# The second norm of the routing stage on ScalarE, its weight and bias on transposed rows, and an expert choice that lags one turn more

**Profiler page.** One profiled execution on the slowest core, in us unless ns is written; L12 is line 12 of the kernel. 1 busy time (PEld: TensorE's weight loads), 2 busy tenths in 40 slices (PEclk: granted clock), 3 DMA queues, 4 the chain that ended last, 5 costly groups with the idle time before them and its releaser, 6 DMA issues. The chain is left out here.

```text
span 2922.8 us, 37176 instructions
## 1 busy us (share of the span) xinstructions
PE 2541.8 (87%) x13866; PEld 1570.0 (54%) x13866; DVE 1381.8 (47%) x2470; ACT 938.9 (32%) x1366; POOL 664.6 (23%) x739
## 2 busy tenths in 40 slices
PE   4887778656886499999999999979868999999999
PEld 3787678545554356656656656655323444444444
DVE  5356446454776244444444444254574434444343
ACT  1333333333321333434434434143232222222222
POOL 0145215544433222222232222110230000000000
PEclk8888878766887699999999999989989999999999
DMA  4002000112201344443543443231340000000000
GB/s 151 0 15 72 29 15 0 58 46 71 87 30 58 142 119 100 137 118 98 158 100 105 142 106 98 79 116 62 126 173 1 29 30 20 10 29 30 29 15 15
DMA packets 75391, 206.02 MB, mean 70 GB/s; under 512 B 16283, under 2 KB 16667, under 8 KB 69146
## 3 DMA queue, kind: packets, MB, share of 16 engines
q1 hardware_dynamic: 55322, 168.87, 16.1%
q0 software_dynamic: 19968, 35.77, 6.2%
HBM read 152.07 MB, written 58.87 MB: 72 GB/s over the span
## 5 line engine op out<-in xcount | busy, mean ns | idle before, releaser
L368 PE MATMUL psP<-m_xT_hi,w_hi 128*128 128x320 f16 x1024 | 307.4, 300 | 1.6 <-DVE m_xT_lo L1755 1.6
L369 PE MATMUL psP<-m_xT_hi,w_lo 128*128 128x320 f16 x1024 | 307.4, 300 | 0.0
L370 PE MATMUL psP<-m_xT_lo,w_hi 128*128 128x320 f16 x1024 | 307.4, 300 | 0.0
L1378 ACT ACTIVATE e_act<-psP,bin_col 128x512 f32<-128x512 f32 x128 | 88.0, 687 | 503.1 <-DVE e_dec L2016 278.5
L368 PE MATMUL psS<-w_hi,m_hT_hi 128*128 128x512 f16 x640 | 242.9, 380 | 0.0
L370 PE MATMUL psS<-w_lo,m_hT_hi 128*128 128x512 f16 x640 | 242.9, 380 | 0.0
L369 PE MATMUL psS<-w_hi,m_hT_lo 128*128 128x512 f16 x640 | 242.9, 380 | 0.0
L1763 DVE SCALAR_TENSOR_TENSOR w_lo<-w_raw,w_hi 128x512 f16<-128x512 f32 x128 | 88.6, 692 | 264.7 <-ACT w_hi L1256 264.7
L368 PE MATMUL psP<-e_xT_hi,win_hi 128*128 128x512 f16 x512 | 196.3, 383 | 6.5 <-issue 6.3
L368 PE MATMUL psS<-wout_hi,e_mT_hi 128*128 128x512 f16 x512 | 195.1, 381 | 4.9 <-DVE e_mT_lo L2025 4.9
L1245 ACT ACTIVATE m_act<-psP 128x640 f32<-128x640 f32 x128 | 90.0, 703 | 340.2 <-PE psP L370 340.2
(11 more groups left out here) (388 smaller groups left out, 5249.0 us busy)
## 6 DMA issues: line engine op xcount, KB each, us to landing
w_raw<-in_L_ffn_moe_w_dram SPq DMA_DIRECT2D x32, 2048.0 KB, 8.1
d_X<-resid SPq DMA_DIRECT2D x16, 1024.0 KB, 5.6
X<-in_x_dram SPq DMA_DIRECT2D x8, 1024.0 KB, 12.2
ln2rows<-b_l SPq DMA_DIRECT2D x32, 256.0 KB, 2.0
resid<-X SPq DMA_DIRECT2D x32, 256.0 KB, 2.8
x<-d_X SPq DMA_DIRECT2D x32, 256.0 KB, 2.0
e_x<-x SPq DMA_DIRECT2D x8, 1024.0 KB, 5.3
out_dram<-e_x SPq DMA_DIRECT2D x8, 1024.0 KB, 4.2
```

The source lines that it names most:

```text
L368: pe.matmul(out, lhs_hi, rhs_hi, start=first, stop=False)
L369: pe.matmul(out, lhs_lo, rhs_hi, start=False, stop=False)
L370: return pe.matmul(out, lhs_hi, rhs_lo, start=False, stop=last)
L1378: nc.scalar.activation(e_act[c % 2][:], bankU(c), ACT.Silu, bias=bin_col[:, c:c + 1], scale=UNSCALE).then_inc(S["e_act"], 1)
```

**Starting point.**

- time, median of 3: 2922.48 us (2919.21 to 2924.15)
- the profiled execution's own time: 2924.78 us
- its span: 2922.8 us
- PE busy: 2541.8 us, 87%
- DVE busy: 1381.8 us, 47%
- ACT busy: 938.9 us, 32%
- POOL busy: 664.6 us, 23%
- mean granted TensorE clock: 0.91

**Task.**

```python
ln2 = _layernorm(hidden_after_attn, ln2_weight, ln2_bias).reshape(-1, H_)
logits = ln2 @ router_weight.T
probs = jax.nn.softmax(logits, axis=-1)
top_p, top_i = jax.lax.top_k(probs, TOP_K)
...
pos = (jnp.cumsum(onehot, axis=0) * onehot).sum(-1) - 1
keep = pos < cap
...
buf = buf.at[exp_idx, pos_c].add(ln2[tok] * keep[:, None].astype(dtype))
h1 = jax.nn.gelu(jnp.einsum('ech,efh->ecf', buf, moe_w1))
h2 = jnp.einsum('ecf,ehf->ech', h1, moe_w2)
```

**Modification.**

- ScalarE writes the second norm (scale by the reciprocal root, bias by minus the mean times it) without weight and bias; these rows are stored for the experts as well.
- Weight and bias are per column, so they are applied where rows lie transposed, with one column per partition: four pieces a tile on ScalarE, for the router and again for each expert's gathered rows. The expert's split then reads SBUF in place of PSUM.
- Logits are copied out of PSUM. Choice, positions and slots of turn n-2 run in turn n, where those of n-1 did; the scatter of turn n-3 runs behind the addition of turn n-1.
- In turns 4 to 7 VectorE reads keys and values from PSUM itself, scores come in pairs, and TensorE's list has another order.

```diff
-                def route(n):
-                    for u in range(WIDE):
-                        act.wait_ge(S["b_l2T"], fourth(n, u))
-                        if n:
-                            act.wait_ge(S["b_lg"], n)
-                        nc.scalar.copy(b_l2T[u][:], turned(u)).then_inc(S["b_l2c"], 1)
+                def second_normed(n, u):
+                    act.wait_ge(S["b_rstd3"], n + 1)
+                    act.wait_ge(S[f"b_l2st{u}"], 16 * (n + 1))
+                    nc.scalar.activation(b_l2[u][:], b_h2[u][:], ACT.Identity, bias=b_rs3[:, 3, u:u + 1], scale=b_rs3[:, 1, u:u + 1]).then_inc(S["b_l2"], 1)
+
+                def weighted(n, u):
+                    act.wait_ge(S["b_l2T"], fourth(n, u))
+                    if n:
+                        act.wait_ge(S["b_lg"], n)
+                    for c in range(KC):
+                        at = slice(c * P, (c + 1) * P)
+                        last = nc.scalar.activation(b_l2T[u][:, at], turned(u)[:, at], ACT.Identity, bias=b2_col[:, c:c + 1], scale=w2_col[:, c:c + 1])
+                    last.then_inc(S["b_l2c"], 1)
...
@@ PE, each turn
-                    for two in ((0, 1), (2, 3)):
-                        for u in two:
-                            keys_values(n, u)
-                        if second_key(n):
-                            for u in two:
-                                queries(n, u)
-                    if n:
-                        for u in range(WIDE):
-                            second_normed_out(n - 1, u)
-                        router(n - 1)
+                    keys_values(n, 0)
+                    keys_values(n, 1)
+                    if second_key(n):
+                        queries(n, 0)
+                        second_normed_out(n - 1, 0)
+                        second_normed_out(n - 1, 1)
+                        queries(n, 1)
+                        second_normed_out(n - 1, 2)
+                        second_normed_out(n - 1, 3)
+                        keys_values(n, 2)
+                        keys_values(n, 3)
+                        router(n - 1)
+                        queries(n, 2)
+                        queries(n, 3)
...
                     for u in range(WIDE):
                         attended_out(n, u)
-                        if n and u == 1:
-                            positions(n - 1)
+                    if n >= 2:
+                        positions(n - 2)
...
@@ VectorE, each turn
-                    if n:
-                        second_layernorm(n - 1)
                     if second_key(n):
-                        differences(n)
-                    if n:
-                        choice(n - 1)
+                        differences(n, (0, 1))
+                    if n >= 2:
+                        choice(n - 2)
                     if second_key(n):
+                        scores(n, (0, 1))
+                        differences(n, (2, 3))
+                        scores(n, (2, 3))
...
                         attended(n)
-                    if n:
-                        slots(n - 1)
                     for u in range(WIDE):
                         attended_low(n, u)
+                    if n >= 2:
+                        slots(n - 2)
...
@@ GpSimd, each turn and the end
-                    if n >= 2:
-                        for u in range(WIDE):
-                            pool.wait_ge(S[f"b_scd{u}"], 32 * (n - 1))
-                        nc.gpsimd.tensor_tensor(r_free[:], eps_col[:], eps_col[:], ALU.add).then_inc(S["b_scfree"], 1)
+                    if n >= 4:
+                        scatter_over(n - 4)
                     if n:
                         added(n - 1)
-                        scattered(n - 1)
...
+                    if n >= 3:
+                        scattered(n - 3)
+                for n in (TURNS - 2, TURNS - 1):
+                    scatter_over(n - 1)
+                    scattered(n)
...
@@ ScalarE, experts
                 def rows_high(e, t):
                     act.wait_ge(S["m_xT"], CT * e + (t + 1))
-                    nc.scalar.activation(m_xT_hi[:, :, t * P:(t + 1) * P], psS[:, t % 2, :].rearrange("p (c n) -> p c n", c=KC), ACT.Copy, scale=ROW_SCALE).then_inc(S["m_xhi"], 1)
+                    for c in range(KC):
+                        at = slice(c * P, (c + 1) * P)
+                        last = nc.scalar.activation(m_rows[:, t, at], psS[:, t % 2, at], ACT.Identity, bias=b2_col[:, c:c + 1], scale=w2_col[:, c:c + 1])
+                    last.then_inc(S["m_xw"], 1)
+                    act.wait_ge(S["m_xw"], CT * e + (t + 1))
+                    nc.scalar.activation(m_xT_hi[:, :, t * P:(t + 1) * P], m_rows[:, t, :].rearrange("p (c n) -> p c n", c=KC), ACT.Copy, scale=ROW_SCALE).then_inc(S["m_xhi"], 1)
```

More of the change, by code:

```diff
@@ L187, in xattn_moe_tree @@
         r_hp, r_pos, r_slot = sb("r_hp", [P, WIDE, 2, EXPERTS]), sb("r_pos", [P, WIDE, 2]), sb("r_slot", [P, WIDE, 2])
-        r_drop, r_free = sb("r_drop", [P, WIDE, 2]), sb("r_free", [P, 1])
+        r_drop, r_free = sb("r_drop", [P, WIDE, 2]), sb("r_free", [P, TURNS])
         r_count = sb("r_count", [P, EXPERTS])
-        r_scat, r_entry = sb("r_scat", [P, WIDE, 2], i32), sb("r_entry", [P, WIDE, 2, 2], i32)
+        r_logits = sb("r_logits", [P, WIDE, EXPERTS])
+        r_scat, r_entry = [sb(f"r_scat{k}", [P, WIDE, 2], i32) for k in range(2)], [sb(f"r_entry{k}", [P, WIDE, 2, 2], i32) for k in range(2)]
         inner.close()
@@ L536, in sp_crossing @@
                     load(sp, dst, name, "d_const")
-                sp.wait_ge(S["d_bgsplit"], 3)
+                sp.wait_ge(*count("d_bgsplit", 3))
                 for b in range(BATCH):
@@ L540, in sp_crossing @@
                         sp.dma_start(to[b][CTX:CTX + 1, DIM:2 * DIM], part[:]).then_inc(S["d_bg"], 16)
-                sp.wait_ge(S["d_fold"], 1)
+                sp.wait_ge(*count("d_fold", 1))
                 load(sp, interp_hi, "interp_hi", "d_late")
@@ L748, in router @@
                         for c in range(KC):
-                            last = pe.matmul(r_logits[:, u, :], b_l2T[u][:, c * P:(c + 1) * P], routerT[:, c, :], start=c == 0, stop=c == KC - 1)
+                            last = pe.matmul(logits_bank[:, u, :], b_l2T[u][:, c * P:(c + 1) * P], routerT[:, c, :], start=c == 0, stop=c == KC - 1)
                     last.then_inc(S["b_lg"], 1)
@@ L795, in pe_routing @@
                         pe.wait_ge(S["w_split"], 3)
[L796 to L805 removed]
+                    keys_values(n, 0)
[9 more added lines that the diff above has]
+                        keys_values(n, 3)
+                        router(n - 1)
+                        queries(n, 2)
+                        queries(n, 3)
+                    else:
+                        keys_values(n, 2)
+                        keys_values(n, 3)
+                        if n:
+                            for u in range(WIDE):
+                                second_normed_out(n - 1, u)
+                            router(n - 1)
                     for u in range(WIDE):
                         attended_out(n, u)
[L808 to L809 removed]
+                    if n >= 2:
+                        positions(n - 2)
                     if n == 0:
@@ L819, in pe_routing @@
                 router(TURNS - 1)
+                positions(TURNS - 2)
                 positions(TURNS - 1)
@@ L905, in pe_crossing @@
                 last.then_inc(S["d_fold"], 1)
-                pe.wait_ge(S["d_ready"], 1)
+                pe.wait_ge(*count("d_ready", 1))
                 def transposed(n):
@@ L1210, in act_routing @@
                 for n in range(TURNS):
-                    for u in range(WIDE):
-                        keys_values(n, u)
-                        if u and n + 1 < TURNS:
-                            normed(n + 1, u - 1)
                     if n:
-                        route(n - 1)
-                    if n + 1 < TURNS:
-                        normed(n + 1, WIDE - 1)
+                        for u in range(WIDE):
+                            second_normed(n - 1, u)
+                            if n >= 2 and u == 1:
+                                route_exps(n - 2)
                     if second_key(n):
+                        weighted(n - 1, 0)
+                        weighted(n - 1, 1)
+                        if n + 1 < TURNS:
+                            normed(n + 1, 0)
+                        weighted(n - 1, 2)
+                        weighted(n - 1, 3)
+                        if n + 1 < TURNS:
+                            for u in (1, 2, 3):
+                                normed(n + 1, u)
+                        logits_out(n - 1)
                         act.wait_ge(S["b_sc"], n - WTURNS + 1)
                         nc.scalar.activation(b_sc[:], b_sc[:], ACT.Tanh, scale=0.5 * ATT_SCALE * UNSCALE).then_inc(S["b_e"], 1)
-                    if n:
-                        route_exps(n - 1)
-                    for u in range(WIDE):
```

(94 more changed lines are left out.)

65 lines of the change are left out of this document (30 added, 35 removed).

**Outcome.** The kernel now needs 0.5% less time.

The changed kernel takes 2907.99 us (median of 4, 2906.66 to 2909.61) against 2922.97 us of the kernel before beside it: ratio 0.995, 95% interval 0.9936 to 0.9964. It is 15.0 us faster. In the profiled executions the span fell from 2922.8 to 2906.7 us, by 16.1.

A forecast was written before the change was run, and what follows sets the result against it. The prediction took waits between engines, with no engine full, to bound the routing stage. A gain of 25 us over seven turns less 14 given back at the end made 11 us less: 2911 us, range 2888 to 2931.

The forecast's parts named there:

- What bounds the stage: Routing stage, about 600 to 975 us: no engine fills it; VectorE waits 31.0 us in two turns for the router's logits.
- the router's place on TensorE hardly moving: Routing turns: the router already came after the second norm's eight VectorE passes, so removing them hardly moves it on TensorE.
- The choice and the slots leave the path: Routing turns, between router and projection: the choice, estimated 4 us in all, and the slots, about 1.5, leave the path.
- ScalarE's pieces for weight and bias: Routing turns: four short pieces a tile cost ScalarE about 3 us more a turn, half hidden; net gain 3 to 4.
- a forecast of 25: Routing stage: the gain of 3 to 4 us a turn comes to 25 us over seven turns.
- Passes that no longer collide: Routing turns: VectorE's second norm passes no longer run beside GpSimd, which brings some more gain, given no size.
- The end gives back 14 us: End of the routing stage: 9 us for later scatters and 5 us for the first expert's five tiles on ScalarE.
- the scatter term: Stage's end: three turns' scatters behind the last addition, about 30 us, some 20 under the router wait: 9 us later.
- Later experts hide the row pieces: Experts after the first: the extra ScalarE time, about 1.2 us a tile, lies under TensorE, which is full there.
- The rival: Routing turns: longer ScalarE chain holds TensorE as the choice did, nothing won per turn, 2936 us; slower given 0.18.

**Why the prediction was nearly right, and for which turns it was not.**

The forecast was 2911 us, 11 less than before; measured were 2908, 15 less. Four names in what follows: the lag is that choice, positions, slots and scatter of a turn run one turn later; the norm's move is that ScalarE writes the second norm, with weight and bias applied to transposed rows; the new order is that of TensorE's list in turns 4 to 7, with the norm's transposes between the queries and two queries behind the router; a turn's mark is the first aggregation of the second norm's statistics.

The main cause of the measured gain is the lag: the choice of experts and their slots no longer stand between the router and the projection. With the lag alone undone the kernel took 2927.05 us, 19.1 more than the changed one and 4 more than the kernel before. Turns 1 to 3 got 20.6 us shorter in all, 6.9 a turn; undoing the lag alone took 15.7 of these back, and TensorE's wait for the choice, 9.1 us before and 0.0 in the changed kernel, came back as 11.2. The other 4.9 us belong to the rest of the change. With the norm's move undone and all else kept, 18.8 of the 20.6 stayed.

Point by point:

- *What bounds the stage.* No engine, but a chain of waits: VectorE's 31.0 us in two early turns for the router. This held. With the lag that wait is 0.0, and putting the choice back in its old place made it 58.1 us in three turns. The forecast also had the router's place on TensorE hardly moving. It moved 2.0 us forward in an early turn: the transposes behind it began 23.7 us after the mark before, and 21.7 now.
- *The choice and the slots leave the path, about 5.5 us by estimate.* Measured: from the first transposes behind the router to the projection it was 6.5 us before and is 2.0 now, so 4.5 left the path, where the forecast had 5.5. The mechanism held, the size was a little high.
- *ScalarE's pieces for weight and bias cost 3 us more a turn, half of it hidden, hence 3 to 4 us gained a turn for all seven.* This is the step that failed, in both directions. In turns 1 to 3 the gain was 6.9 us. The 16 pieces took 5.67 us, where four copies took 2.34 at 0.585, so their size was right; but they began 11.1 us after the turn's mark, where the copies began 14.6 after it. About 1.4 of these 3.5 us come from ScalarE's new order, which writes one tile fewer of the next turn's norms ahead of them (with the norm's move undone the copies began 13.2 us after the mark), and about 2.1 from GpSimd's roots, which come that much earlier. So the chain to the router grew shorter, not longer. In turns 4 to 7 the gain was 1.1 us a turn. There the two queries behind the router and the waits for the norm's rows took back most of what the choice set free: TensorE's wait for attended rows fell by 8.5 us in four turns, that for the norm's rows rose by 2.9, and its busy time rose by 1.4, which leaves about the 4.3 that was measured. That the sum of the seven turns came out at 24.9 for a forecast of 25 is luck: two errors that cancel.
- *Passes that no longer collide bring some more.* GpSimd's root steps fell from 1.39 to about 1.02 us, and its chain ended 7.7 us after the mark in place of 9.8. With the norm's move undone the steps took 1.39 us again, and an early turn took 34.7 us for 34.1: so this is worth about 0.6 us a turn there, together with everything else that the norm's move did.
- *The end gives back 14 us: 9 for scatters, 5 for the first expert's rows.* The mechanism was right and the scatter term too large. The last scatter step ended 6.3 us later relative to the last statistics (42.1 for 35.8), and from the first row on ScalarE to the first activation it went from 11.8 to 16.5 us, 4.7 more. (Five tiles at the forecast's 1.2 us would be 6, not 5.) Together 11.0, for 10.8 measured. The two parts simply add in two more traces: with the norm's move undone the scatter ended 10.6 us later and the rows took 0.2 more, for an end that was 10.6 longer; with the lag undone it ended 3.2 us earlier and the rows took 5.6 more, for an end 2.7 longer.
- *Later experts hide the row pieces.* They did: 1925.6 and 1925.3 us from the first activation to the end, though the row pieces add 119.7 us of work on ScalarE.
- *The rival, that the longer ScalarE chain holds TensorE as long as the choice did.* It would have come to 2936 us. It wasn't so in the early turns. Something of its kind exists, though: with eight idle passes of 128 x 512 values put on VectorE ahead of the choice, ScalarE stood 8.1 us in a late turn waiting to write an exponential that lies between two tiles of the norm, the late turns went from 48.3 to 57.6 us, and the kernel took 2953.3 us.

What I hadn't seen is that the gain needs no norm's move. The lag with TensorE's old order and VectorE's old norm took 2903.33 us (ratio to before 0.9926, interval 0.991 to 0.9943; the change 0.9936 to 0.9964). The norm's move pays only beside the new order, where the transposes between the queries want their rows early: 13.4 us of wait and longer matmuls without it (210.0 us for the late turns), 193.2 us with it. In the old order it did not pay: both together took 2911.31 us there. The 4.7 us between 2903.33 and 2907.99 lie in the late turns by one trace of each (187.9 against 193.2 us); the two kernels were not timed side by side, and their intervals overlap by a little (0.9936 to 0.9943), so how much faster the smaller change is stays open. That kernel also keeps ScalarE's new order, the copied logits, VectorE's own read of keys and values and the scores in pairs, which no run undid; so how much of the 9.6 us that its late turns gained (197.5 to 187.9) is the lag's is not shown.

TensorE's own busy time in the late turns moves between 158.6 and 168.9 us with the same matmuls. The mean granted clock of these stretches doesn't order it: it is 0.84 before, 0.89 in the changed kernel, and 0.85 both in the kernel with the lag, the old norm and the new order (168.9 us busy) and in the one with the lag, the old norm and the old order (158.6). What counts is which instructions meet the lower level. A matmul of 512 columns takes 0.38 us at the upper level (2.4 GHz, 1.00 in the profile) and 0.63 at the lower (1.2 GHz, 0.50), and the queries' mean was 380 ns before and 440 with the lag, the old norm and the new order. Stretches of one late turn of the kernel with 440 ns (us, then busy PE, PEld, DVE, ACT, POOL, then PEclk, DMA, GB/s):

```profile
756.24:760.00 3.76, 3.42 (x19) 1.56 (x17) 3.72 (x16) 0.00 (x0) 1.77 (x3) 1.00 0.00 0
760.00:764.00 4.00, 1.93 (x10) 1.16 (x11) 4.00 (x8) 0.00 (x0) 3.61 (x6) 0.91 0.29 110
764.00:768.00 4.00, 4.00 (x15) 1.73 (x14) 3.49 (x17) 1.86 (x5) 3.67 (x8) 0.67 0.81 217
768.00:772.00 4.00, 4.00 (x39) 3.73 (x38) 3.90 (x13) 4.00 (x8) 3.83 (x5) 1.00 1.01 386
```

TensorE waited 1.74 us for the norm's rows before 761.40 us and 0.67 before 762.73; the query matmuls from 763.22 us took 0.60 to 0.63 us each, those from 766.85 again 0.38. In the kernel before, TensorE had no wait in the same part of a turn (728 to 740 us), and the clock was 1.00. With both parts and the old order it is the router that meets the lower level: behind waits of 1.25 and 0.77 us the clock of one turn was 0.50 from 726 to 734 us, and over the four turns the router's matmuls took 330 ns on average in place of 260. That the waits brought the clock down is argued from this order of events; no run changed the waits and nothing else.

**What to carry to other kernels.**

When a chain of small steps (a choice, an index, a count) stands between two large pieces of work on an engine that runs its list in order, let it lag one turn before making any of its producers faster: with the lag TensorE's wait for the choice was gone, and without it the wait stayed (11.2 us in three turns) although VectorE was freed of the norm. Price the same change separately for turns of different make-up, and look at what moves up into the freed place. Before keeping a second half of a change, time the first without it. Here the norm's move took 60 us of work off VectorE (1384.2 to 1324.1 us, with the lag in both), and outside the order that it came with the kernel was 8.0 us slower with it by the medians (2911.31 against 2903.33).

**What the runs showed of the hardware.**

- GpSimd's steps over 128 x 4 values took longer while VectorE ran passes with two operands in SBUF. Its root step in turns 1 to 3, in the kernel before (groups of instructions, 600 to 700 us), where it ran beside the second norm's passes, and then in the changed kernel:

```profile
L2150 POOL TENSOR_TENSOR b_rs<-b_rs,half_neg 128x4 f32<-128x4 f32 x6 | 8.3, 1391 | 0.5
```

```profile
L2205 POOL TENSOR_TENSOR b_rs<-b_rs,half_neg 128x4 f32<-128x4 f32 x6 | 6.1, 1022 | 0.5
```

  The other way round, two of VectorE's passes at the stage's end took 3.57 us beside GpSimd's addition, against 1.38 for two at 649.31 us, where GpSimd ran only small steps. The Trainium skill, SBUF — State Buffer, section Who interferes with whom, says that a VectorE instruction with two SBUF inputs contends with a GpSimd instruction that reads SBUF. With that rule the trace agrees: 1391 against 1022 ns.
- A piece of a quarter of the size takes three quarters of the time on ScalarE: 0.455 us on average for 128 x 128 with weight and bias, 0.6 for one copy of 128 x 512 out of PSUM. Four pieces one after the other, which overlap, take 1.50 us (timeline of ScalarE in the changed kernel, the first expert's first rows):

```profile
964.88 1.50 ACT L1293 ACTIVATE m_rows<-psS,ln_b,ln_w 128x128 f32<-128x128 f32 x4 [18.82 <-PE psS L365]
966.42 0.63 ACT L1296 ACTIVATE m_xT_hi<-m_rows 128x512 f16<-128x512 f32 x1
```

  The Trainium skill, ScalarE: Activation LUTs, section Rules for kernel authors, gives about 0.3 us and 0.83 ns per element, from which an estimate for 128 is 0.41 us. The trace has 0.455 for one, and that decides.
